# Stage 3 of a graph network: x @ W as three passes of high and low parts, with two pairs of banks for the turned rows

### Which function is being tuned?

```python
h = jnp.maximum(_layernorm(x), 0.0)              # x: 50000 x 256, float32
x = x + _L0_gnn_ref(h, ...)                      # stages 1 and 2, and the first part of stage 3
h = jnp.maximum(_layernorm(x), 0.0)              # stage 3
self_term = h @ W                                # W: 256 x 256, stage 3: the product that changes
agg = segment_sum((h @ M)[src], dst)             # 12500 edges, stage 4
x = x + relu(self_term + agg)
```

### What was edited?

The turned rows are copied to `hTh` in the type float32r (a rounded float32, the high part), and VectorE subtracts that from the turned rows in PSUM to give the low part `hTl`. W is split in the same way once, before the groups. The product becomes high x high, high x low and low x high, each a float32r matmul, all added up in PSUM. Since the PSUM banks of a turn are now read by two engines, turns alternate between `pair[1]` and the two single banks; the product moves to lag 7 and the last addition to lag 8. `gr` moves into the space of the weights W1s and W2s, which stage 3 doesn't use otherwise.

```diff
@@ -1355,9 +1358,17 @@
 
             return W1s[:, t // 2, t % 2 * CH:(t % 2 + 1) * CH] if t < 4 else W2s[:, t - 4, :]
 
+        def gr(f):
+
+            return (W1s, W2s)[f][:].rearrange("p a b -> p (a b)")[:, 0:KC * GC].rearrange("p (a b) -> p a b", a=KC)
+
         def tile_of(pr, j):
 
             return pr[:, j // 2, (j % 2) * CH:(j % 2 + 1) * CH]
+
+        def turned(f, c):
+
+            return pair[1][:, c, :] if f == 0 else bank[c][:, :]
 
         def flat(t, p, n):
             return t.rearrange("p a b -> p (a b)")[0:p, 0:n * CH]
@@ -1365,10 +1376,12 @@
         with ExitStack() as scope, nc.Block() as block:
             xhr = sb("xhr", [P, RL - KEPT, T, CH], scope=scope)
             yr = sb("yr3", [P, RL - KEPT, KC, GC], scope=scope)
-            gr = sb("gr", [P, 2, KC, GC], scope=scope)
             x1r = sb("x1r", [P, RU, T, CH], scope=scope)
             h1r = sb("h1r", [P, 2, T, CH], scope=scope)
-            h1T = sb("h1T", [P, 2, KC, GC], scope=scope)
+            hTh = sb("hTh", [P, 2, KC, GC], FP32R, scope=scope)
+            hTl = sb("hTl", [P, 2, KC, GC], FP32R, scope=scope)
+            Wsh = sb("Wsh", [P, KC, CH], FP32R, scope=scope)
+            Wsl = sb("Wsl", [P, KC, CH], FP32R, scope=scope)
             orr = sb("orr", [P, OL, T, CH], scope=scope)
             slot = sb("slot", [P, UW // RU, RU * T], I32, scope=scope)
             st6 = sb("st6_3", [P, RU, T, 6], scope=scope)
@@ -1410,7 +1423,7 @@
                     ahead = back(at, -LEAD)
                     if not is_int(ahead[0]) or ahead[0] >= RL:
                         load(ahead)
-                    late = back(at, 8)
+                    late = back(at, 9)
                     if inside(late, NG):
                         k = late[0]
                         s, _ = ring(late, OL)
@@ -1484,7 +1497,7 @@
                         y = y_slot(s)
                         after(act, gt_made, k - 1)
                         for c in range(KC):
-                            last = act.activation(gr[:, f, c, 0:m], y[:, c, 0:m], ACT.Relu,
+                            last = act.activation(gr(f)[:, c, 0:m], y[:, c, 0:m], ACT.Relu,
                                                   bias=gnQ[:, c:c + 1], scale=gnP[:, c:c + 1])
                         last.then_inc(g_done, 1)
                     three = back(at, 3)
@@ -1504,7 +1517,7 @@
                         act.wait_ge(h1t_made, k + 1)
                         after(act, u_made, k - 1)
                         for c in range(KC):
-                            last = act.activation(h1T[:, s, c, 0:n], pair[1][:, c, 0:n], ACT.Copy)
+                            last = act.activation(hTh[:, s, c, 0:n], turned(s, c)[:, 0:n], ACT.Copy)
                         last.then_inc(h1t_kept, 1)
                     four = back(at, 4)
                     if inside(four, NG):
@@ -1519,6 +1532,7 @@
                                                   bias=n3[0:p, s, j:j + 1], scale=r3[0:p, s, j:j + 1])
                         last.then_inc(h1_done, 1)
 
+                act.activation(Wsh[:], Ws[:], ACT.Copy).then_inc(ws_high, 1)
                 act.wait_ge(v1_made, 1)
                 act.activation(row[4], row[3], ACT.Sqrt, bias=eps[:]).then_inc(s1_made, 1)
                 act.wait_ge(v2_made, 1)
@@ -1581,17 +1595,28 @@
                         for j in range(n):
                             last = dve.bn_aggr(mv[0:p, s, j, :], st6[0:p, s, j, :])
                         last.then_inc(var3_done, 1)
-                    seven = back(at, 7)
-                    if inside(seven, NG):
-                        k = seven[0]
-                        s, used = ring(seven, OL)
-                        b, _ = ring(seven, RU)
+                    eight = back(at, 8)
+                    if inside(eight, NG):
+                        k = eight[0]
+                        s, used = ring(eight, OL)
+                        b, _ = ring(eight, RU)
                         p, n = group_shape(k)
                         dve.wait_ge(u_made, k + 1)
                         after(dve, o_out[s], 16 * used)
                         dve.scalar_tensor_tensor(out=flat(orr[:, s, :, :], p, n), in0=flat(pair[2][:, :, :], p, n),
                                                  scalar=0.0, in1=flat(x1r[:, b, :, :], p, n),
                                                  op0=ALU.max, op1=ALU.add).then_inc(o_done, 1)
+                    six = back(at, 6)
+                    if inside(six, NG):
+                        k = six[0]
+                        s, _ = ring(six, 2)
+                        n = columns(k)
+                        dve.wait_ge(h1t_kept, k + 1)
+                        after(dve, u_made, k - 1)
+                        for c in range(KC):
+                            last = dve.tensor_tensor(hTl[:, s, c, 0:n], turned(s, c)[:, 0:n],
+                                                     hTh[:, s, c, 0:n].bitcast(FP32), ALU.subtract)
+                        last.then_inc(h1t_low, 1)
 
                 count = [0]
 
@@ -1642,7 +1667,9 @@
                 link(dve.tensor_tensor(gnP[:], row[5], row[12], ALU.mult))
                 link(dve.tensor_tensor(row[11], row[11], row[12], ALU.mult))
                 dve.tensor_tensor(gnQ[:], row[11], gnbv, ALU.add).then_inc(gn_ready, 1)
-                rounds(dve, step, NG, UW, 1, 7)
+                dve.wait_ge(ws_high, 1)
+                dve.tensor_tensor(Wsl[:], Ws[:], Wsh[:].bitcast(FP32), ALU.subtract).then_inc(ws_low, 1)
+                rounds(dve, step, NG, UW, 1, 8)
 
             @block.tensor
             def _(pe):
@@ -1656,9 +1683,9 @@
                         for j in range(n):
                             for c in range(KC):
                                 last = pe.transpose(tile_of(pair[0], j)[0:p, c * P:(c + 1) * P],
-                                                    gr[:, s, c, j * p:j * p + p], ident[:])
+                                                    gr(s)[:, c, j * p:j * p + p], ident[:])
                         last.then_inc(gt_made, 1)
-                        if is_int(k) and k < 6:
+                        if is_int(k) and k < 5:
                             turn_over(pe, bank[0][:, :], 1)
                     five = back(at, 5)
                     if inside(five, NG):
@@ -1666,23 +1693,26 @@
                         s, _ = ring(five, 2)
                         p, n = group_shape(k)
                         pe.wait_ge(h1_done, k + 1)
-                        after(pe, h1t_kept, k)
+                        after(pe, h1t_low, k - 1)
                         for c in range(KC):
                             for j in range(n):
-                                last = pe.transpose(pair[1][:, c, j * p:j * p + p],
+                                last = pe.transpose(turned(s, c)[:, j * p:j * p + p],
                                                     h1r[0:p, s, j, c * P:(c + 1) * P], ident[0:p, 0:p])
                         last.then_inc(h1t_made, 1)
-                    six = back(at, 6)
-                    if inside(six, NG):
-                        k = six[0]
-                        s, _ = ring(six, 2)
-                        p, n = group_shape(k)
-                        pe.wait_ge(h1t_kept, k + 1)
+                    seven = back(at, 7)
+                    if inside(seven, NG):
+                        k = seven[0]
+                        s, _ = ring(seven, 2)
+                        p, n = group_shape(k)
+                        if is_int(k) and k == 0:
+                            pe.wait_ge(ws_low, 1)
+                        pe.wait_ge(h1t_low, k + 1)
                         after(pe, o_done, k)
                         for j in range(n):
-                            for c in range(KC):
-                                last = pe.matmul(tile_of(pair[2], j)[0:p, :], h1T[:, s, c, j * p:j * p + p],
-                                                 Ws[:, c, :], start=c == 0, stop=c == KC - 1)
+                            parts = [(t, w, c) for c in range(KC) for t, w in ((hTh, Wsh), (hTh, Wsl), (hTl, Wsh))]
+                            for i, (t, w, c) in enumerate(parts):
+                                last = pe.matmul(tile_of(pair[2], j)[0:p, :], t[:, s, c, j * p:j * p + p],
+                                                 w[:, c, :], start=i == 0, stop=i == len(parts) - 1)
                         last.then_inc(u_made, 1)
 
                 pe.wait_ge(mu_in, 1)
@@ -1695,7 +1725,7 @@
                 last.then_inc(vg_made, 1)
                 pe.wait_ge(v1_made, 1)
                 turn_over(pe, bank[0][:, :], 4)
-                rounds(pe, step, NG, UW, 1, 6)
+                rounds(pe, step, NG, UW, 1, 7)
         kept.close()
 
 
```

More of the change, by code:

```diff
@@ L1347, in gnn_kernel @@
         h1t_kept = sem("h1t_kept")
+        h1t_low = sem("h1t_low")
+        ws_high = sem("ws_high")
+        ws_low = sem("ws_low")
         u_made = sem("u_made")
```

### Where does the old version spend its time?

One profiled execution on the slowest core, in us unless ns is written; L12 is line 12 of the kernel. 1 busy time (PEld: TensorE's weight loads), 2 busy tenths in 40 slices (PEclk: granted clock), 3 DMA queues, 4 the chain that ended last, 5 costly groups with the idle time before them and its releaser, 6 DMA issues. The chain is left out here.

```text
span 2469.5 us, 49485 instructions
## 1 busy us (share of the span) xinstructions
PE 2369.2 (96%) x12271; PEld 2016.3 (82%) x12271; DVE 2055.3 (83%) x5707; ACT 1714.3 (69%) x3449; POOL 1713.0 (69%) x1599
## 2 busy tenths in 40 slices
PE   7999998799999999999999999979999989989997
PEld 5888886688888888888888888859887989969876
DVE  7999997598888888888888888957776767759986
ACT  6999997366666666666666666548887878846654
POOL 4777776677667667677667667537776767747776
PEclk8999999899999999999999999989999999999999
DMA  7899995313444444444443444369999999645653
GB/s 253 277 279 276 277 279 163 120 58 126 166 153 154 147 150 162 152 145 146 164 151 144 147 160 152 126 238 411 411 410 402 405 384 397 252 156 162 171 168 114
DMA packets 255790, 531.59 MB, mean 215 GB/s; under 512 B 55280, under 2 KB 142601, under 8 KB 255650
## 3 DMA queue, kind: packets, MB, share of 16 engines
q1 hardware_dynamic: 195250, 459.36, 50.9%
q0 software_dynamic: 59808, 70.24, 10.2%
q10 hardware_dynamic: 592, 0.54, 0.1%
HBM read 340.23 MB, written 286.84 MB: 254 GB/s over the span
## 5 line engine op out<-in xcount | busy, mean ns | idle before, releaser
L1011 POOL DMA_INDIRECT ar<-sum_table,idx x392 | 464.2, 1184 | 177.6 <-issue 96.5
L1058 ACT ACTIVATE r<-pair,bnC,bnA 128x512 f32<-128x512 f32 x392 | 306.1, 781 | 380.3 <-PE pair L1259 377.8
L1458 POOL DMA_INDIRECT x1d_table<-x1r,slot x392 | 384.0, 980 | 151.9 <-issue 115.3
L1166 DVE CAST rH<-r 128x512 fp32r<-128x512 f32 x392 | 387.1, 987 | 95.3 <-ACT r L1058 95.3
L1684 PE MATMUL pair<-Ws,h1T 128*128 128x256 f32 x1568 | 359.2, 382 | 6.4 <-DVE orr L1592 4.9
L1684 PEld LDWEIGHTS pair<-Ws,h1T 128*128 128x128 f32 x1568 | 291.8, 191 | 47.9 <-issue 11.0
L1275 PE MATMUL bank<-rH,W2h 128*128 128x512 f32 (+1 forms) x784 | 305.2, 389 | 1.8 <-ACT yr L1072 1.8
L1275 PE MATMUL bank<-rL,W2h 128*128 128x512 f32 (+1 forms) x784 | 305.3, 389 | 0.0
L1275 PE MATMUL bank<-rH,W2l 128*128 128x512 f32 (+1 forms) x784 | 304.4, 388 | 0.0
L1175 DVE TENSOR_TENSOR rL<-r,rH 128x512 fp32r<-128x512 f32 x392 | 279.3, 712 | 13.5
L826 PE MATMUL bank<-hr 128*128 128x257 f32 (+1 forms) x1568 | 274.7, 329 | 10.6 <-ACT hr L525 10.6
(11 more groups left out here) (246 smaller groups left out, 5247.5 us busy)
## 6 DMA issues: line engine op xcount, KB each, us to landing
xr<-in_x SPq DMA_DIRECT2D x186, 512.0 KB, 3.8
x_table<-x1r SPq DMA_DIRECT2D x97, 512.0 KB, 14.8
out<-orr SPq DMA_DIRECT2D x97, 512.0 KB
xh_table<-xr SPq DMA_DIRECT2D x89, 512.0 KB, 2.6
yT_table<-yr SPq DMA_DIRECT2D x89, 512.0 KB, 3.3
xh_kept<-xh_table SPq DMA_DIRECT2D x57, 512.0 KB, 16.3
y_stays<-yT_table SPq DMA_DIRECT2D x57, 512.0 KB, 16.0
xhr<-xh_table SPq DMA_DIRECT2D x32, 512.0 KB, 15.4
```

What stands on the lines that cost most here:

```text
L1011: pool.indirect_dma_start(ar[0:p, s, j, :], None, sum_table[:, :], bass.IndirectOffsetOnAxis(ap=idx[0:p, s, j:j + 1], axis=0), bounds_chec ...
L1058: act.activation(r32[:, m, 0:n], z_ps[m][:, 0:n], ACT.Relu, bias=bnC[:, m:m + 1], scale=bnA[:, m:m + 1]).then_inc(r_kept, 1)
L1166: dve.tensor_copy(rH[:, s, m, 0:n], r32[:, m, 0:n]).then_inc(rh_kept, 1)
L1458: pool.indirect_dma_start(x1d_table[:, :], bass.IndirectOffsetOnAxis(ap=slot[0:p, part, s * T + j:s * T + j + 1], axis=0), x1r[0:p, s, j, ...
```

### What were the times without the change?

| | before |
|---|---|
| median of 3 runs | 2468.4 us (2466.92 to 2468.51) |
| profiled execution, its own time | 2471.18 us |
| span of the profile | 2469.5 us |
| granted TensorE clock, mean | 0.981 |
| PE (TensorE matmul) busy | 2369.2 us, 96% |
| DVE (VectorE) busy | 2055.3 us, 83% |
| ACT (ScalarE) busy | 1714.3 us, 69% |
| stage 3's product with W, first to last start | 1662.1 to 2194.6 us |

### What happened to the run time?

Change in run time: +0.56%.

| | before | after |
|---|---|---|
| median of 8 runs | 2468.5 us (2466.15 to 2470.53) | 2481.27 us (2479.85 to 2486.11) |
| span of the profile | 2469.5 us | 2479.8 us |
| PE busy | 2369.2 us | 2340.2 us |
| DVE busy | 2055.3 us | 2173.5 us |
| ACT busy | 1714.3 us | 1715.5 us |

The ratio is 1.0056, with a 95% interval of 1.0045 to 1.0067: the kernel became 12.8 us slower. TensorE works 29 us less and VectorE 118 us more. A pass is here one entry of TensorE in the trace: the eight float32 matmuls of a group were 16 entries, the 24 float32r matmuls are 24.

What follows compares the result with a forecast made beforehand. It took TensorE and the DMA engines as full in stage 3, with VectorE the next limit. A 20 us loss, mostly regained through DMA slack, plus 2 to 4 us of drain gave 2473 us, between 2452 and 2496.

Steps and rivals of the forecast that it cites:

- TensorE would stop being the limit: Stage 3, product: 24 shorter passes take about 2.7 us instead of 3.62, so TensorE needs 4.4 us a group.
- VectorE would become the limit, with 5.35 us of work: Stage 3: two subtractions out of PSUM add about 1.25 us to VectorE's 4.1 us a group.
- A wait of about 0.1 us for ScalarE's copy: Stage 3, VectorE: the subtraction sometimes waits for ScalarE's copy of the same group, perhaps 0.1 us.
- The longer period would cost 20 us: Stage 3: a period of about 5.4 us, 0.2 us above the steady one, over 98 groups loses 20 us.
- slack for the DMA queues would give back most of them: Stage 3: a 5.4 us period leaves the DMA queues about 4% of slack, returning most of the 20 us.
- The two hitches: Stage 3, at the DMA limit: stalls followed twice by a fallen clock; the whole stage averages 5.43 us a group, not 5.21.
- 2 to 4 us for the extra step in the drain: End of stage 3: the added step of lag costs 2 to 4 us once, when the stage drains.
- The way to the other side that was named: Stage 3: hitches vanish and the subtractions overlap their neighbours, giving a period of 5.25 us and about 2455 us.

### Why was the prediction right in its direction and short in its size?

The prediction was 2473 us, slower by 4.5 us; measured was 2481.3, slower by 12.8. The main cause is that VectorE waits for ScalarE: its subtraction needs ScalarE's copy, which stands behind a square root that itself waits for VectorE. With the copy put ahead of the square root and nothing else changed, the kernel took 2463.8 us.

A period is the time from one group's addition that makes x1 to the next one's, on VectorE: 5.20 us on average in undisturbed stretches of stage 3 before, 5.48 after. VectorE stops twice in the stage, ahead of group 47 and of group 71 of the 98. Around these stops lie three long stretches, groups 4 to 46, 49 to 70 and 73 to 97, and at the end the drain, in which the pipeline empties.

- **TensorE would stop being the limit: right.** It expected the product to fall from 3.6 to 2.7 us a group and TensorE to need 4.4 us. The 24 passes start 0.12 us apart, 2.9 us, and TensorE needs 4.7 us: with the two subtractions left out it was busy 30.00 of 30 us at that period. The difference had no effect. With only 16 passes and both subtractions kept, the three long stretches of the stage took what they took with 24.
- **VectorE would become the limit, with 5.35 us of work: right in kind.** The two subtractions last 1.29 us together, forecast at 1.25, and VectorE works 5.25 of 5.48 us. By the Trainium skill, "VectorE: DVE Perf Modes", in the section on the TRN2 errata, a float32 `tensor_tensor` addition of N elements takes (N + 151) / 0.96 ns, 691 ns for 512; the trace agrees, with 687 ns for one subtraction, one of whose two inputs lies in PSUM.
- **A wait of about 0.1 us for ScalarE's copy: the term that was mis-sized.** It is 0.23 us in nearly every group (23.9 us in 92 waits), and the missing overlap with the addition ahead of it costs 0.09 more. This is the main cause of the slowdown. With the copy put ahead of the square root and nothing else changed, the period fell from 5.48 to 5.16 us and the kernel took 2463.8 instead of 2481.3 us; of the 18.2 us that the stage became shorter, 15.4 lie in the three long stretches. VectorE's work alone leaves a period of 5.16 us, no longer than the 5.20 of the kernel before. That the forecast of 5.35 + 0.1 us came as near to 5.48 as it did is luck: the work was put 0.10 us too high and the wait 0.13 too low. The wait could have been summed beforehand, since the trace of before has ScalarE's square root waiting for VectorE's variances, and the copy behind it:

```profile
2003.43 0.30 ACT L1497 ACTIVATE sd<-mv,eps 128x4 f32<-128x4 f32 x1 [0.47 <-DVE mv L1582]
2003.64 1.07 ACT L1507 ACTIVATE h1T<-pair 128x512 f32<-128x512 f32 x2
```

  These 0.30 + 1.07 us stand against the 1.2 us of VectorE's one operation between the variances and the subtraction.
- **The longer period would cost 20 us, and slack for the DMA queues would give back most of them: partly right.** The loss was more than 20: 93 groups times 0.28 us are 26 us. The DMA engines gave back 6: in the first long stretch, 42 groups, 0.28 us each would be 11.8 us, and 6.0 were lost, because those groups were already held at 5.34 us by the DMA engines. With the subtractions left out they took 224.5 us, as they did before the change (224.4), and VectorE waited for the output's store instead. No run changed the transfers themselves, so the floor is shown and its reason is argued.
- **The two hitches, stalls that are followed by a lower clock and that the forecast tied to the DMA limit, would give back time, or vanish: they stayed.** In all six kernels profiled VectorE stops for 4 to 6.6 us ahead of the addition of group 47 and again of group 71 (counted from 0), with "issue" as the cause, and ScalarE and TensorE stop beside it, in kernels that wait for the output's store and in those that don't. VectorE's additions there belong to steps 48 and 72 of a loop whose body is 24 steps long, so these are the places where the loop goes back to its start; at steps 24 and 96, where the body is entered and left, there is no stop. That this restart is the cause is argued from the count, not tested. What did shrink is the aftermath, by 3.9 and 2.6 us. Before, TensorE waited 3.46 us behind the first stop for ScalarE's copy, because the next turn needed the same PSUM banks; after, its turns alternate and it doesn't wait there. Taking that wait away by the copy's order alone, in the kernel before and with its float32 product kept, saved 3.8 and 1.4 us. What the shorter product adds isn't shown: with 16 passes in place of 24 the stretches around the stops took 22.6 and 23.5 us, not less than the 21.6 and 22.2 with 24.
- **2 to 4 us for the extra step in the drain: not there.** The drain took 34.3 us, and 34.6 before. Its last additions of `orr` are 4.5 us apart instead of 5.1, since the product is shorter, which pays for the step.

The sum with measured terms: 26 us for 93 longer periods, less 6 for groups that the DMA engines held anyway, less 8 at the two stops (6.4 that they shrank by, and 1.7 for the six longer periods in them), leaves 12, the 12.1 us that the stage grew by from group 4 on.

The way to the other side that was named, a period of 5.25 us with the subtractions overlapping and no hitches, at 2455 us, exists in part. The changed kernel with the copy first has a period of 5.16 us but keeps its stops, and at 2463.8 us it is faster than the kernel before (ratio 0.9975). But the kernel before gains as much from that order alone (2463.5 us, ratio 0.9977), behind the two stops. So the split product in itself is worth nothing here. It is a balance: with the copy first in both kernels, the three long stretches add up to 461.9 us with the split product and 458.5 with the float32 product, the two around the stops to 40.8 and 44.9 us. In the long stretches the DMA engines and VectorE hold back what it frees on TensorE.

### What carries over to other kernels?

When an operation is added to an engine that has idle time, add up what each engine's order makes the others wait for, and not only their work: here 0.30 + 1.06 us of ScalarE stood against 1.2 us of VectorE between the variances and the subtraction, and that decided between 2463.8 and 2481.3 us. Divide a long stretch by its number of groups before a period seen in a clean window is called the limit: over 42 groups 5.34 us stood beside the 5.20 of a clean window, and in the difference VectorE was waiting for stores. When a reordering mends a changed kernel, try it in the kernel before as well, or its gain is booked to the wrong change.

### What did the runs show of the hardware?

A float32r pass of 256 columns with its own weight load starts 0.12 us after the one ahead of it, at a granted clock of 1.00. By the Trainium skill, "TensorE: Matmul & The Clock Gate", in the section "Wait — 56ns, not 53.3ns?", back-to-back matmuls on the warm array start N / 2.4 GHz + about 2.5 ns apart, which makes an estimate of 109 ns for 256 columns; the trace has 120 with a weight load at each, and the measurement decides.

With 16 passes a group TensorE's granted clock stayed at 1.00 (2.4 GHz) in a stretch in which it was busy 86.20 of 115 us. It fell in the first groups of the stage (0.79 over 8 us in the kernel before) and lower behind the first stop (0.53 over 8 us before, 0.65 after), where TensorE had gone without work for 2.5 and 3.5 us (before) or 4.5 us (after) at a time. Eight turns took 1.97 us there, where they take 1.04 at 1.00, so most of that stretch was at the lower level of 1.2 GHz.
